# Squared-softplus attention with experts on 8 cores: one Softplus for Exp and Ln, reciprocal and Sqrt for the layernorm's rstd

## The chip, the cores and the metric

One Trainium2 chip, all 8 of its cores. One launch; the time is the device time of the slowest core, in microseconds. Every core runs the same program on other data: two cores share a batch element and take alternate blocks of 512 query rows of it. The cores do not talk to each other.

## The reference

One layer, with layernorm behind each residual add. `x` is 4 x 4096 x 1024, 16 heads of 64, 8 experts of 1024 x 1024, two chosen for each row.

```
qkv    = x @ w_qkv.T                       # q, k, v by head
p      = softplus(q k^T * 64**-0.5)        # softplus(s) = ln(1 + exp(s))
p      = (p * p) * causal
attn   = p / (sum_k p + 1e-9)
x      = layernorm(x + (attn @ v) @ w_proj.T + b_proj)
probs  = softmax(x @ router_w.T); top 2, weights normalized
x      = layernorm(x + sum over the 2 of (x @ W_e + prob_e) * weight_e)
layernorm(y) = (y - mean) / sqrt(var + 1e-5)
```

## The kernel before

**Tiling.** A core owns 2048 query rows, in four slots of 512 (`NSLOT`, `QS`). Slot 0 sees 1024 keys, slot 1 2048, slot 2 3072, slot 3 4096 (`ENV`). Keys go in groups of 128, and two groups make a *pair* (`PAIRS`: 4, 8, 12 and 16 pairs by slot). Heads go two at a time (`hp`, 8 of them).

**Stages.** First q is made for all heads (`qall`, in SBUF). Then comes the attention in 16 steps, `seq` (line 882 on): pass 0 goes over the 8 head pairs with slots 0 and 1 (96 pairs of key groups), pass 1 over the 8 head pairs with slots 2 and 3 (224 pairs). Beside the attention of one step, k and v of the next step are made from `x` (`kv_groups`); those of pass 0 are stored to DRAM and loaded again in pass 1. When pass 0's epilogues are done, the work of the first 1024 rows behind the attention (projection, layernorm, router, experts; `post_thunks(0)`) is cut into thunks that pass 1 runs beside its pairs, one heavy thunk in a pair. The last stage runs what is left of it and the same for the second 1024 rows.

**The pair loop.** All engines run in the order in which the program was written out; an instruction waits on semaphores, and what is behind it on its engine waits too. For each pair the order is: four score matmuls into `psS` (2048 f32 columns, four banks, one buffer), with a wait for the Exp of the pair before; the attention-times-V matmuls of the pair two back (`pop_av`, into `psA` and `psB`); two groups of k or v for the next step, as long as there are any (through `psK` and `psV` in turn, each emptied by a copy on DVE); one epilogue item (row sums, their reciprocals, stores of them to DRAM and broadcasts back, which POOL's queue issues); at most one heavy thunk. Then on ACT

- Exp from `psS` to `t_exp` (bf16, scale 0.125), behind the scores and the Ln of the pair before,
- Ln with bias 1 from `t_exp` to `spb` (bf16), behind the square of the pair before (`spb_user[0]`),

and on DVE the square `spb * spb` into one half of `pbb` (halves in turn, `par`), behind the attention-times-V matmuls of two pairs back; in the last four pairs of a slot a multiplication with the mask follows.

**Queues.** POOL's queue issues, in program order, the loads of `x` (`xkb`, two buffers), of the k and v weights (`wqK`), the expert weights (`qall` in pass 1, `ewh2` in the last stage), and the row-sum stores and broadcasts (`scr`, `bcb`). SP's queue issues the k and v stores and loads, the residual rows (`stream`) and results.

**Layernorm.** `mk_ln_batch` (line 591) makes mean, variance and rstd for 8 or 4 tiles of rows at once: five small DVE instructions for variance + 1e-5 in `lnv16`, then on ACT Ln and Exp with scale -0.5, which gives `lnr16`. It runs six times: three times inside pass 1, three times in the last stage. The router's `gating` uses Exp on ACT, once for each half of the rows.

In the profile all instructions have the line of the helper that replays them (L1066), so groups are told apart by their tiles.

Of the kernel before, what the change touches and what calls it, by code (L numbers as in the profile page):

```python
# [8 lines left out]
BF16 = mybir.dt.bfloat16  # L9
FP8 = mybir.dt.float8e4  # L10
AF = mybir.ActivationFunctionType
# [23 lines left out]
OFF_T = SB0 + 164096  # L35
OFF_SP = SB0 + 168192
# [28 lines left out]
def build_program(debug=DEBUG):  # L65
# [24 lines left out]
    A = nc.alloc_sbuf_tensor_at  # L90
# [10 lines left out]
    ewh2 = A("ewh2", [128, 8192], BF16, offset=OFF_WPT).ap()  # L101
    xq0 = A("xq0", [128, 8192], BF16, offset=OFF_T).ap()
    xq1 = A("xq1", [128, 8192], BF16, offset=OFF_ATTN).ap()
    t_exp = A("t_exp", [128, 2048], BF16, offset=OFF_T).ap()
    spb = A("spb", [128, 2048], BF16, offset=OFF_SP).ap()
    pbb = A("pbb", [128, 4096], BF16, offset=OFF_P).ap()
    bcb = A("bcb", [128, 512], BF16, offset=OFF_BC).ap()
    rsb2 = [A("rsb0", [128, 1024], F32, offset=OFF_RS).ap(),
# [17 lines left out]
    lnv16 = A("lnv16", [128, 16], F32, offset=OFF_LN16 + 128).ap()  # L126
    lnr16 = A("lnr16", [128, 16], F32, offset=OFF_LN16 + 192).ap()
# [13 lines left out]
    with contextlib.ExitStack() as ctx:  # L141
        En = ctx.enter_context
        psS = En(nc.psum_tensor("psS", [128, 2048], F32)).ap()
# [4 lines left out]
        sem = {n: En(nc.semaphore("s" + n)) for n in SEMN}  # L148

        def emit(e, method, *args, w=(), i=(), **kw):  # L150
            out = []
            for nm, n in i:
                ctr[nm] += n
                out.append(ctr[nm])
            recs[e].append((tuple(w), method, args, kw, tuple(i)))
            return out[0] if len(out) == 1 else (out or 0)
# [23 lines left out]
        def load_wpT_chunk(c):  # L180
# [6 lines left out]
             i=[("V", 1)])  # L187
# [45 lines left out]
        for hp in range(NHP):  # L233
            for qt in range(NSLOT):
# [10 lines left out]
                for c in range(8):  # L245
# [6 lines left out]
                    else:  # L252
# [6 lines left out]
                        w=wc,  # L259
                        i=([("T", 1)] if c == 7 else ()))  # L260
                col = 2048 * hp + 512 * qt
                sv = emit("s", "copy", qall[:, col:col + 512],
                          ps, w=[(sem["T"], lq)], i=[("S", 1)])
# [123 lines left out]
                    yield gV  # L387

        s_exp_prev = 0
        s_ln_prev = 0  # L390
        v_sq_prev = 0
        t_av_prev = ctr["T"]
        av_evac_prev = 0
# [132 lines left out]
        def post_thunks(half):  # L526
# [64 lines left out]
            def mk_ln_batch(which, c0, cnt=8):  # L591
                def f():
                    key = "stats" if which.startswith("ln1") else "stats2"
                    wts = [(sem["V"], st[(key, t)])
                           for t in range(c0, c0 + cnt)]
                    v2 = emit("v", "tensor_scalar", lnm16[:, c0:c0 + cnt],
                              lnm16[:, c0:c0 + cnt], 1.0 / D, None, ALU.mult,
                              w=wts, i=[("V", 1)])
                    v3 = emit("v", "tensor_scalar", lnq16[:, c0:c0 + cnt],
                              lnq16[:, c0:c0 + cnt], 1.0 / D, None, ALU.mult,  # L600
                              w=[(sem["V"], v2)], i=[("V", 1)])
                    v4 = emit("v", "tensor_tensor", lnv16[:, c0:c0 + cnt],
                              lnm16[:, c0:c0 + cnt], lnm16[:, c0:c0 + cnt],
                              ALU.mult, w=[(sem["V"], v3)], i=[("V", 1)])
                    v5 = emit("v", "tensor_tensor", lnv16[:, c0:c0 + cnt],
                              lnq16[:, c0:c0 + cnt], lnv16[:, c0:c0 + cnt],
                              ALU.subtract, w=[(sem["V"], v4)], i=[("V", 1)])
                    v5e = emit("v", "tensor_scalar", lnv16[:, c0:c0 + cnt],
                               lnv16[:, c0:c0 + cnt], 1e-5, None, ALU.add,
                               w=[(sem["V"], v5)], i=[("V", 1)])  # L610
                    sx = emit("s", "activation", lnr16[:, c0:c0 + cnt],
                              lnv16[:, c0:c0 + cnt], AF.Ln,
                              w=[(sem["V"], v5e)], i=[("S", 1)])
                    sy = emit("s", "activation", lnr16[:, c0:c0 + cnt],
                              lnr16[:, c0:c0 + cnt], AF.Exp, scale=-0.5,
                              w=[(sem["S"], sx)], i=[("S", 1)])
                    st[("rstd", which)] = sy
                return f

# [267 lines left out]
        spb_user = {0: 0, 1: 0}  # L887
        for si, (hp, p) in enumerate(seq):
# [3 lines left out]
            if si == 2:  # L892
                for t_ in range(8):
# [3 lines left out]
                        w=([(sem["T"], guard[7])] if t_ == 0 else ()),  # L897
                        i=[("LSTR", 16)])
# [9 lines left out]
            for slot in PASS_SLOTS[p]:  # L908
                npair = PAIRS[slot]
                for j in range(npair):  # L910
# [11 lines left out]
                    for kk in range(2):  # L922
                        kgi = 2 * j + kk
                        for h in range(2):
# [7 lines left out]
                                w=(wts if (kk == 0 and h == 0) else ()),  # L932
                                i=([("T", 1)] if (kk == 1 and h == 1) else ()))
# [37 lines left out]
                            v_cool[0] = 1  # L971
                    par = gpair[0] % 2
                    gpair[0] += 1
                    wexp = [(sem["T"], t_sc)]
                    if s_ln_prev:
                        wexp.append((sem["S"], s_ln_prev))
                    s_exp_prev = emit("s", "activation", t_exp,
                                      psS[:, 0:2048], AF.Exp,
                                      w=wexp, i=[("S", 1)], scale=0.125)
                    wln = [(sem["S"], s_exp_prev)]  # L980
                    if spb_user[0]:
                        wln.append((sem["V"], spb_user[0]))
                    s_ln_prev = emit("s", "activation", spb, t_exp, AF.Ln,
                                     w=wln, i=[("S", 1)], bias=1.0)
                    v_sq_raw = emit("v", "tensor_tensor",
                                    pbb[:, 2048 * par:2048 * par + 2048],
                                    spb, spb, ALU.mult,
                                    w=[(sem["S"], s_ln_prev),
                                       (sem["T"], t_av_prev)], i=[("V", 1)])
                    spb_user[0] = v_sq_raw  # L990
                    v_sq_prev = v_sq_raw
                    if j >= npair - 4:
                        vw = [(sem["V"], v_sq_raw)]
# [28 lines left out]
        if debug:  # L1022
            emit("g", "dma_start", dbg["attn"], attn,
                 w=[(sem["V"], ctr["V"]), (sem["T"], ctr["T"])],
                 i=[("DBG", 16)])
# [7 lines left out]
        for t_ in range(8, 16):  # L1033
            emit("y", "dma_start", stream_t[t_],
                 ap(d_xot, 1024 * 128 * t_, [[1024, 128], [1, 1024]]),
                 w=(w_s2 if t_ == 8 else ()), i=[("LSTR", 16)])
# [9 lines left out]
        if debug:  # L1046
            emit("g", "dma_start", dbg["h1fm"], h1fm,
                 w=[(sem["V"], ctr["V"])], i=[("DBG", 16)])
# [99 lines left out]
```

How the kernel before makes its waits and increments, by code:

```python
            def run(eng):  # L1058
                for waits, method, args, kw, incs in recs[key]:
                    for s, val in waits:
                        if val:
                            eng.wait_ge(s, val)
                    if method == "wait_ge":
                        eng.wait_ge(*args)
                        continue
                    instr = getattr(eng, method)(*args, **kw)
                    for nm, n in incs:
                        instr.then_inc(sem[nm], n)
```

## Time and profile before

| | us |
|---|---|
| median of 3 runs | 2113.99 |
| the three runs | 2046.49, 2114.13, 2113.99 |
| profiled execution, span of the slowest core (core 3) | 2040.2 |
| spans of the 8 cores in it | 2009.8 to 2040.2 |
| granted TensorE clock, median of each die | 0.887, 0.890 |

The profile is of one execution of its own; its span is the time from the first to the last instruction of a core, and it belongs beside the shortest of the three runs. Engines: PE is TensorE's matmul, PEld its weight load, DVE VectorE, ACT ScalarE, POOL GpSimd, SP SyncE. A busy PE counts the pipelined matmuls with modelled ends. PEclk is the granted share of TensorE's clock (1.0 is 2.4 GHz, 0.5 is 1.2 GHz), as a mean over a stretch. An idle time is put down to the semaphore that came last.

### The profile page before, as it was taken

What the parts mean: (1) busy time and instruction counts of PE and PEld (TensorE: products, weight loads), DVE (VectorE), ACT (ScalarE), POOL (GpSimd) and SP (SyncE); (2) the same over time, 40 slices, a digit from 0 to 9 for tenths busy, and PEclk for the clock granted to TensorE, in tenths of its full rate; (3) what the DMA queues carried; (4) which work ended last, traced back from release to release, by engine and by line L of the source; (5) the groups of instructions that cost most, each with busy time, mean ns of one, the idle gap of its engine ahead of it and who ended that gap; (6) DMA issues with size and microseconds to landing.
All of it is one profiled execution on the core that took longest, in us unless ns stands there. A gap on an engine that the chain in (4) does not pass through costs nothing.

```text
span 2040.2 us, 26095 instructions; the slowest of 8 cores (2009.8 to 2040.2 us)
## 1 busy us (share of the span) xinstructions
PE 1456.4 (71%) x7968; PEld 638.4 (31%) x7968; DVE 1155.7 (57%) x1524; ACT 1234.5 (61%) x687; POOL 245.5 (12%) x362
## 2 busy tenths in 40 slices
PE   1967666666777785758887887688884436599991
PEld 0433333333333232323433333234331112344440
DVE  0026757777666666655666555456667437444446
ACT  0229867888887979969788696597897720000000
POOL 1000111111111010020110200201100001022110
PEclk9978887888898989889999999899996758599995
DMA  9888677876875033281471833714300023144542
GB/s 159 111 120 129 106 154 127 127 114 105 139 119 79 1 66 55 42 119 22 81 101 28 114 57 59 107 22 81 50 1 6 0 72 119 22 77 70 82 63 82
DMA packets 146384, 162.47 MB, mean 80 GB/s; under 512 B 8784, under 2 KB 135888, under 8 KB 146128
## 3 DMA queue, kind: packets, MB, share of 16 engines
q0 software_dynamic: 137328, 128.10, 44.1%
q1 hardware_dynamic: 8928, 32.71, 4.4%
q8 instruction: 75, 1.23, 0.2%
q14 instruction: 53, 0.43, 0.1%
HBM read 269.65 MB, written 16.97 MB: 140 GB/s over the span
## 4 chain that ended last, share of the span: by engine, by line
PE 32%; ACT 28%; DMA 17%; DVE 11%; issue 10%; POOL 1%; DVEq 1%; ACTq 0%; SPq 0%; POOLq 0%
ACT spb L1066 14%; ACT t_exp L1066 14%; PE psK L1066 13%; PE psV L1066 11%; DMA xkb<-xkf 6%; PE psS L1066 4%; DVE pbb L1066 3%; DMA qall<-ew 3%; PE psA L1066 2%; DMA bcb<-scr 2%; DMA xq<-xqf 2%; PE psB L1066 2%; DMA scr<-rsb 2%; DVE rsb L1066 2%; DVE stream L1066 2%
## 5 line engine op out<-in xcount | busy, mean ns | idle before, releaser
L1066 ACT ACTIVATE t_exp<-psS 128x2048 bf16<-128x2048 f32 x320 | 600.7, 1877 | 225.2 <-PE psS L1066 202.5
L1066 ACT ACTIVATE spb<-t_exp 128x2048 bf16<-128x2048 bf16 x320 | 611.2, 1910 | 83.9 <-DVE pbb L1066 41.7
L1066 DVE TENSOR_TENSOR pbb<-spb 128x2048 bf16<-128x2048 bf16 x320 | 390.1, 1219 | 270.8 <-ACT spb L1066 254.1
L1066 PE MATMUL psS<-qall,kb 64*128 64x512 bf16 x1280 | 211.4, 408 | 217.8 <-ACT t_exp L1066 195.9
L1066 PE MATMUL psA<-pbb,vb 128*65 128x512 bf16 x640 | 272.2, 425 | 78.4 <-DVE vb L1066 31.3
L1066 PE MATMUL psB<-pbb,vb 128*65 128x512 bf16 x640 | 268.8, 420 | 0.0
L1066 ACT ACTIVATE lnr<-lnv 128x4 f32<-128x4 f32 (+1 forms) x6 | 1.2, 206 | 365.0 <-DVE lnv L1066 365.0
L1066 DVE SCALAR_TENSOR_TENSOR stream<-psK,gates,stream 128x512 f32<-128x512 f32 x128 | 95.8, 748 | 144.2 <-PE psK L1066 143.8
L1066 PE MATMUL psK<-qall,h1fm 128*128 128x512 bf16 x512 | 128.0, 395 | 53.4 <-DMA qall<-ew 39.8
L1066 DVE TENSOR_TENSOR pbb<-pbb,mkb 128x2048 bf16<-128x2048 bf16 x128 | 156.8, 1225 | 13.4 <-DVE pbb L1066 0.2
L1066 PEld LDWEIGHTS psA<-pbb,vb 128*65 128x65 bf16 x640 | 74.5, 116 | 275.1 <-issue 246.4
L1066 DVE SCALAR_TENSOR_TENSOR stream<-psV,gates,stream 128x512 f32<-128x512 f32 x128 | 95.7, 748 | 103.6 <-PE psV L1066 103.2
L1066 PEld LDWEIGHTS psS<-qall,kb 64*128 64x128 bf16 x1280 | 43.2, 95 | 339.5 <-issue 337.2
L1066 POOL DMA_DIRECT2D xkb<-xkf x64 | 57.3, 897 | 745.2 <-PE psK L1066 438.2
L1066 PE MATMUL psV<-qall,h1fm 128*128 128x512 bf16 x512 | 124.0, 386 | 12.5 <-DVE kb L1066 6.7
L1066 PE MATMUL psK<-ewh,h1fm 128*128 128x512 bf16 x512 | 122.6, 383 | 6.4 <-DVE g_t L1066 6.4
L1066 PE MATMUL psV<-ewh,h1fm 128*128 128x512 bf16 x512 | 121.2, 380 | 0.0
L1066 DVE CAST kb<-psK 128x512 bf16<-128x512 f32 x32 | 22.1, 692 | 160.6 <-PE psK L1066 160.3
L1066 PE MATMUL psK<-xkb,wqK 128*128 128x512 bf16 x256 | 77.9, 459 | 31.4 <-DMA xkb<-xkf 22.6
L1066 PE MATMUL psS<-xq,wqA 128*128 128x512 bf16 x256 | 62.2, 407 | 45.5 <-DMA xq<-xqf 41.5
L1066 PEld LDWEIGHTS psB<-pbb,vb 128*65 128x65 bf16 x640 | 76.3, 119 | 40.5 <-issue 12.3
L1066 PEld LDWEIGHTS psK<-qall,h1fm 128*128 128x128 bf16 x512 | 50.2, 100 | 116.9 <-issue 64.8
(90 smaller groups left out, 1421.7 us busy)
## 6 DMA issues: line engine op xcount, KB each, us to landing
xkb<-xkf POOLq DMA_DIRECT2D x64, 1024.0 KB, 11.9
qall<-ew POOLq DMA_DIRECT2D x64, 256.0 KB, 7.3
ewh<-ew POOLq DMA_DIRECT2D x64, 256.0 KB, 6.0
wqK<-wq POOLq DMA_DIRECT2D x16, 512.0 KB, 8.3
stream<-xot SPq DMA_DIRECT2D x16, 512.0 KB, 11.4
wqA<-wq POOLq DMA_DIRECT2D x8, 768.0 KB, 20.9
out<-stream SPq DMA_DIRECT2D x12, 512.0 KB, 2.6
kvs<-vb SPq DMA_DIRECT2D x8, 520.0 KB, 11.0
```

The lines of the kernel that those rows point to most:

```text
L1066: instr = getattr(eng, method)(*args, **kw)
```

## The change

Exp and Ln become one activation, Softplus with scale 0.125, straight from `psS` to `spb`. The room of `t_exp` becomes a second `spb`, and the two are used in turn (`par`): an activation waits for the square of two pairs back, no longer for the one before it. The next scores wait for this activation, as they waited for Exp. In `mk_ln_batch` Ln and Exp become a reciprocal on DVE and a Sqrt on ACT. The order of all other instructions stays as it was, on every engine and queue.

```diff
@@ -101,8 +101,8 @@
     ewh2 = A("ewh2", [128, 8192], BF16, offset=OFF_WPT).ap()
     xq0 = A("xq0", [128, 8192], BF16, offset=OFF_T).ap()
     xq1 = A("xq1", [128, 8192], BF16, offset=OFF_ATTN).ap()
-    t_exp = A("t_exp", [128, 2048], BF16, offset=OFF_T).ap()
-    spb = A("spb", [128, 2048], BF16, offset=OFF_SP).ap()
+    spb2 = [A("spb0", [128, 2048], BF16, offset=OFF_T).ap(),
+            A("spb1", [128, 2048], BF16, offset=OFF_SP).ap()]
     pbb = A("pbb", [128, 4096], BF16, offset=OFF_P).ap()
     bcb = A("bcb", [128, 512], BF16, offset=OFF_BC).ap()
     rsb2 = [A("rsb0", [128, 1024], F32, offset=OFF_RS).ap(),
@@ -387,7 +387,6 @@
                     yield gV
 
         s_exp_prev = 0
-        s_ln_prev = 0
         v_sq_prev = 0
         t_av_prev = ctr["T"]
         av_evac_prev = 0
@@ -608,12 +607,12 @@
                     v5e = emit("v", "tensor_scalar", lnv16[:, c0:c0 + cnt],
                                lnv16[:, c0:c0 + cnt], 1e-5, None, ALU.add,
                                w=[(sem["V"], v5)], i=[("V", 1)])
-                    sx = emit("s", "activation", lnr16[:, c0:c0 + cnt],
-                              lnv16[:, c0:c0 + cnt], AF.Ln,
-                              w=[(sem["V"], v5e)], i=[("S", 1)])
+                    v5r = emit("v", "reciprocal", lnv16[:, c0:c0 + cnt],
+                               lnv16[:, c0:c0 + cnt],
+                               w=[(sem["V"], v5e)], i=[("V", 1)])
                     sy = emit("s", "activation", lnr16[:, c0:c0 + cnt],
-                              lnr16[:, c0:c0 + cnt], AF.Exp, scale=-0.5,
-                              w=[(sem["S"], sx)], i=[("S", 1)])
+                              lnv16[:, c0:c0 + cnt], AF.Sqrt,
+                              w=[(sem["V"], v5r)], i=[("S", 1)])
                     st[("rstd", which)] = sy
                 return f
 
@@ -971,23 +970,19 @@
                             v_cool[0] = 1
                     par = gpair[0] % 2
                     gpair[0] += 1
+                    spb = spb2[par]
                     wexp = [(sem["T"], t_sc)]
-                    if s_ln_prev:
-                        wexp.append((sem["S"], s_ln_prev))
-                    s_exp_prev = emit("s", "activation", t_exp,
-                                      psS[:, 0:2048], AF.Exp,
+                    if spb_user[par]:
+                        wexp.append((sem["V"], spb_user[par]))
+                    s_exp_prev = emit("s", "activation", spb,
+                                      psS[:, 0:2048], AF.Softplus,
                                       w=wexp, i=[("S", 1)], scale=0.125)
-                    wln = [(sem["S"], s_exp_prev)]
-                    if spb_user[0]:
-                        wln.append((sem["V"], spb_user[0]))
-                    s_ln_prev = emit("s", "activation", spb, t_exp, AF.Ln,
-                                     w=wln, i=[("S", 1)], bias=1.0)
                     v_sq_raw = emit("v", "tensor_tensor",
                                     pbb[:, 2048 * par:2048 * par + 2048],
                                     spb, spb, ALU.mult,
-                                    w=[(sem["S"], s_ln_prev),
+                                    w=[(sem["S"], s_exp_prev),
                                        (sem["T"], t_av_prev)], i=[("V", 1)])
-                    spb_user[0] = v_sq_raw
+                    spb_user[par] = v_sq_raw
                     v_sq_prev = v_sq_raw
                     if j >= npair - 4:
                         vw = [(sem["V"], v_sq_raw)]
```

## Rows read from the trace of the kernel before

**Rows 1.** The page: the span, then busy time, share and instructions of each engine.
```profile
span 2040.2 us, 26095 instructions; the slowest of 8 cores (2009.8 to 2040.2 us)
...
PE 1456.4 (71%) x7968; PEld 638.4 (31%) x7968; DVE 1155.7 (57%) x1524; ACT 1234.5 (61%) x687; POOL 245.5 (12%) x362
```

**Rows 2.** The page, costliest groups: busy us, mean ns | idle before, releaser.
```profile
L1066 ACT ACTIVATE t_exp<-psS 128x2048 bf16<-128x2048 f32 x320 | 600.7, 1877 | 225.2 <-PE psS L1066 202.5
L1066 ACT ACTIVATE spb<-t_exp 128x2048 bf16<-128x2048 bf16 x320 | 611.2, 1910 | 83.9 <-DVE pbb L1066 41.7
```

**Rows 3.** Busy time by stretch: its bounds, length, PE, PEld, DVE, ACT, POOL, PEclk, DMA share, GB/s.
```profile
140.50:591.10 450.60, 309.77 (x2044) 147.44 (x2044) 309.93 (x413) 363.56 (x193) 68.23 (x101) 0.86 0.77 124
591.10:1645.70 1054.60, 779.34 (x4204) 323.13 (x4204) 639.42 (x796) 849.42 (x455) 107.17 (x160) 0.91 0.36 56
...
1034.80:1099.20 64.40, 51.54 (x251) 19.83 (x249) 38.06 (x39) 60.57 (x33) 2.81 (x4) 1.00 0.33 51
...
1645.70:2040.20 394.50, 284.92 (x1300) 129.89 (x1300) 196.99 (x291) 1.50 (x7) 52.36 (x76) 0.83 0.37 76
```

**Rows 4.** Waits of ACT in pass 0: who, for whom, us, times, longest.
```profile
ACT t_exp L1066 <- PE psS L1066: 81.1, 15, 32.2
ACT spb L1066 <- DVE pbb L1066: 19.6, 21, 2.2
```

**Rows 5.** Waits of ACT in pass 1, same columns.
```profile
ACT t_exp L1066 <- PE psS L1066: 121.4, 57, 14.9
ACT spb L1066 <- DVE pbb L1066: 22.1, 21, 3.7
```

**Rows 6.** Waits of all engines over the whole span, same columns.
```profile
ACT spb L1066 <- DVE pbb L1066: 41.7, 42, 3.7
...
PE psK L1066 <- DMA qall<-ew: 39.8, 4, 14.6
```

**Rows 7.** Timeline of a pair in pass 1: start, length, engine, instruction [idle before].
```profile
957.07 1.88 ACT L1066 ACTIVATE t_exp<-psS 128x2048 bf16<-128x2048 f32 x1
...
959.19 0.61 PE L1066 MATMUL psS<-qall,kb 64*128 64x512 bf16 x4 [0.71 <-ACT t_exp L1066]
...
959.73 0.41 PE L1066 MATMUL psA<-pbb,vb 128*65 128x512 bf16 x1
...
960.62 1.89 PE L1066 MATMUL psK<-qall,h1fm 128*128 128x512 bf16 x8
961.09 1.88 ACT L1066 ACTIVATE t_exp<-psS 128x2048 bf16<-128x2048 f32 x1
```

**Rows 8.** Timeline, a pair in which ACT waited for scores.
```profile
349.93 0.60 PE L1066 MATMUL psS<-qall,kb 64*128 64x512 bf16 x4
...
350.69 1.88 ACT L1066 ACTIVATE t_exp<-psS 128x2048 bf16<-128x2048 f32 x1 [1.81 <-PE psS L1066]
```

**Rows 9.** Timeline, an expert thunk and the scores behind it.
```profile
996.61 1.89 PE L1066 MATMUL psK<-qall,h1fm 128*128 128x512 bf16 x8 [0.37 <-DVE vb L1066]
...
998.43 0.60 PE L1066 MATMUL psS<-qall,kb 64*128 64x512 bf16 x4
```

**Rows 10.** Timeline, DVE in a masked pair.
```profile
1091.22 1.22 DVE L1066 TENSOR_TENSOR pbb<-spb 128x2048 bf16<-128x2048 bf16 x1 [0.81 <-ACT spb L1066]
...
1093.69 0.74 DVE L1066 SCALAR_TENSOR_TENSOR stream<-psK,gates,stream 128x512 f32<-128x512 f32 x1
```

**Rows 11.** Busy time by stretch, one head pair of pass 0.
```profile
433.60:488.30 54.70, 37.94 (x257) 18.15 (x258) 40.21 (x54) 45.66 (x25) 8.57 (x13) 0.91 0.74 111
```

**Rows 12.** The chain of waits in order of time: start, length, what.
```profile
470.85 17.17 DMA xkb<-xkf
```

**Rows 13.** Instruction groups by form, small ones: busy us, mean ns | idle before.
```profile
L1066 ACT ACT_TABLE_LOAD x1 | 1.3, 1283 | 45.6 <-PE psS L1066 45.6
...
L1066 ACT ACTIVATE lnr<-lnv 128x4 f32<-128x4 f32 x4 | 0.8, 206 | 275.6 <-DVE lnv L1066 275.6
...
L1066 DVE RECIPROCAL g_rd<-g_rd 128x8 f32<-128x8 f32 x4 | 0.8, 203 | 0.4
```

## The prediction

> **What bounds the kernel now.** I read the busy shares first [rows 1]. ACT has 1234.5 us of work in a span of 2040.2 us, more than half of the span, and nearly all of it is two groups, Exp (`t_exp`, 600.7 us) and Ln (`spb`, 611.2 us) [rows 2]. An average over stages proves nothing, so the table by stage came next [rows 3]: from 140.5 us on, pass 0 (96 pairs of key groups) 450.6 us, pass 1 (224 pairs) 1054.6 us, and the last stage 394.5 us. In pass 1 ACT is busy 849 of 1055 us and PE 779; in the last stage ACT is busy 1.5 us, so nothing that this change takes off ACT can shorten that stage or the first.
>
> The waits of ACT tell how many pairs it really limits. In pass 0 its Exp waited for scores 15 times and its Ln for a free `spb` 21 times [rows 4], which leaves 60 of 96 pairs in which ACT ran without a wait; in pass 1 it is 57 and 21 [rows 5], which leaves 146 of 224. Those 206 pairs are the ones the change can shorten. The timeline of such a pair is regular [rows 7]: Exp starts at 957.07 and the next at 961.09, 4.02 us for 1.88 + 1.91 us of work. PE, behind it, has its scores done and sits still until Exp frees `psS`.
>
> **What a pair costs when Ln is gone.** Three limits are left, and each comes from a row.
> - The loop over the one `psS` buffer. Exp that starts at 957.07 ends at 958.95, the scores of the next pair start 0.24 us later [rows 7], and where ACT waits for scores, Exp starts 0.76 us after the first score matmul (349.93 to 350.69) [rows 8]. With one activation of 1.88 us that is 0.24 + 0.76 + 1.88 = 2.88 us. Before, the scores were made during Ln; now nothing covers them, so ACT idles about 1 us in each pair.
> - PE. Scores to the attention-times-V matmuls 0.54 us, these 0.89 us [rows 7], an expert thunk to the next scores 1.82 us (996.61 to 998.43) [rows 9]: 3.25 us. One whole stretch of 16 such pairs says the same: 64.4 us long, PE busy 51.5 us, that is 3.22 a pair [rows 3].
> - DVE. In a masked pair square, mask and expert add run from 1091.22 to 1094.43, 3.21 us [rows 10]; without the mask it is square and expert add alone. So DVE does not go past PE, but comes level with it where there is a mask.
>
> A Softplus is not in this trace. Below I bound it by Exp from `psS` (1877 ns) and by Ln with its bias (1910 ns) [rows 2]; it reads f32 from `psS`, writes bf16 and has no bias, so I take 1877. The far end is two such passes with a table load for each, 2 x (1.88 + 1.28) = 6.32 us; it is a rival below.
>
> **The sum.** *Pass 1*: 146 pairs. Most hold one thunk and go from 4.03 to 3.25 us; those with key and value groups but no thunk save between 0.45 and 1.15, so I take 0.76 for all: 146 x 0.76 = 111 us. The bounds are half of it (56, where transfers come late) and 146 x 1.15 = 168. The pairs that ACT already waits in are limited by PE or by a transfer, and I give them nothing.
>
> *Pass 0*: 60 pairs, at most 60 x 1.15 = 69 us, at least nothing. Here another chain runs beside ACT. From one head pair's first key group to the next lie 54.7 us (433.6 to 488.3), in which DVE is busy 40.2 us, DMA for 74%, and the last 17.2 us are one load of `xkb` [rows 11, 12]. That load stands on POOL's queue behind the row-sum stores and broadcasts of the pair before it, each of which waits for DVE and for a landing. Faster pairs bring the start of the load forward by a few us, but its 17 us stay. I take half of the bound, 35 us.
>
> *Table loads*: the trace has one, 1283 ns [rows 13]. With Sqrt for the layernorm beside Softplus and the router's Exp, the order on ACT (Softplus, Sqrt, Softplus, Exp, Softplus, Sqrt, Softplus, Sqrt, Softplus, then Sqrt, Exp, Sqrt in the last stage) needs 11 more if no two of them share a table, 14 us, and only 9, 12 us, if Softplus and Exp share one. The load stands behind the semaphore wait, as the first one did behind its 45.6 us [rows 13], so none is hidden under the wait; I count 12 us, with 4 as the lower bound, if only the three of the last stage are seen. The reciprocal on DVE (203 ns) takes the place of an Ln on ACT (206 ns) [rows 13] on the same chain: nothing, for six of them. The Trainium skill (ScalarE: Activation LUTs, What ACT_TABLE_LOAD costs) puts a switch at about 2.66 us with its drain. By it 11 switches would cost 29 us, and the sum would end 17 us higher; this trace has only the load itself, and I stay with it.
>
> *The second result buffer*: the 42 waits of Ln for `spb`, 41.7 us in all [rows 6], lie in pairs that I have given nothing. An activation now waits for the square two pairs back, which has been done for over 2 us, so this wait should vanish, but PE or DVE is what is late there. Nothing is moved on SP's or POOL's queue.
>
> Together 111 + 35 - 12 = 134 us. The profiled execution spans 2040.2 us and the shortest of the three runs is 2046.5, 6.3 us around the span; 2046.5 - 134 = 1912, said as **1910 us**. The median of the runs shown, 2114, comes from two runs that are 3.3% longer than the profiled one; on an execution of that kind the same sum ends near 1910 x 1.033 = 1973, and the range keeps that inside.
>
> **Rivals.**
> 1. *The loop alone decides.* If PE's and DVE's work fits under 2.88 us in nearly all of the 206 pairs, the gain is 206 x 1.15 - 12 = 225 us and the time 1821. For it: DVE waits less for ACT, so its casts free `psK` and `psV` sooner. Against it: PE's own 3.22 us in the thunk stretches.
> 2. *The feeds decide.* Loads of `xkb`, expert weights, row sums and broadcasts stand in one order on POOL's queue. PE already waited 39.8 us for expert weights, four times, up to 14.6 us [rows 6], and pass 0 has its 17 us load. If each stretch gained is given back at the next load, pass 0 brings nothing and pass 1 half or less: a gain of 44 us or under, 2003 to 2046, about 2020. Against it: DMA's share in pass 1 is 0.36, and an expert group's weights may start eight thunks ahead.
> 3. *Softplus is not one pass* (the other side). If an activation takes x, the pair takes 1.0 + x, and above x = 3.03 us it is slower than the 4.03 of today. At 6.32 us, 206 pairs lose 3.3 us each, 680 us, and the time is above 2720. Against it: Ln is a function of the same kind, and it ran as 320 instructions of 1910 ns with one table load in the whole program [rows 2, 13]. The Trainium skill (ScalarE: Activation LUTs, Same chain, other wiring) says of Ln that AWS's "multipass" form is two table sets and two full activations over one output. By that rule Softplus could be split as well; this trace shows Ln unsplit, and no row shows Softplus.
>
> **Chances.** The forecast (1850 to 1980, longer executions included) 0.66, the loop alone 0.14, the feeds 0.14, more than one pass 0.06. A measurement of this kernel tells about 2%, 41 us, from no change: the first two cases are faster by more, of the third 0.04 is, the fourth is slower. So faster 0.84, same 0.10, slower 0.06. From 1815 (the loop alone at 1821) to 1990 (1973 and the best of the feeds) leaves out 0.06 and most of the 0.14.
>
> **What would show it.** The profile after should have 320 Softplus of 1877 to 1910 ns, no `t_exp`, ACT busy near 635 us, and spacings of 3.2 to 3.4 us between activations in the thunk stretches, with PE rather than ACT busy throughout (PE's granted clock 1.00, the level of 2.4 GHz, as in 1034.8 to 1099.2 now [rows 3]). Pass 1 should last about 945 us, pass 0 about 415, the last stage 395 to 400. PE's waits for the activation should be left only in pairs without a thunk. The sum fails in pass 0 if the spacing of the first key groups stays at 54.7 us or drops under 49; it fails in pass 1 if thunk pairs stay above 3.7 us, or if waits for expert weights grow well past 40 us; and the whole of it fails if an activation lasts longer than 3 us.

## The result and the profile after

| | before | after |
|---|---|---|
| runs, us | 2046.49, 2114.13, 2113.99, 2046.04 | 1944.29, 2064.13, 1938.95, 1934.38 |
| median of the runs | 2080.24 | 1941.62 |
| profiled execution, span | 2040.2 | 1942.6 |

The ratio is 0.9483, 95% interval 0.9451 to 0.9516: 5.2% faster, about 106 us. The two runs of 2114 and the one of 2064 had a lower clock on a die and are left out of the ratio. Forecast were 1910 us and a gain of 134.

The page of the changed kernel, its span, busy times and two groups (the columns are those of [rows 1, 2]):

```profile
span 1942.6 us, 25017 instructions; the slowest of 8 cores (1907.7 to 1942.6 us)
...
PE 1410.1 (73%) x7839; PEld 630.0 (32%) x7968; DVE 1145.9 (59%) x1530; ACT 636.5 (33%) x372; POOL 245.5 (13%) x362
...
L1061 ACT ACTIVATE spb<-psS 128x2048 bf16<-128x2048 f32 x320 | 600.6, 1877 | 787.9 <-PE psS L1061 648.0
...
L1061 ACT ACT_TABLE_LOAD x12 | 15.4, 1283 | 444.0 <-DVE lnv L1061 363.7
```

320 Softplus of 1877 ns stand where [rows 2] had 640 activations. ACT's 1234.5 us [rows 1] are 636.5 now, and it waits 648 us for scores. There are 12 table loads instead of one. PE, at 73%, is the busiest engine, as it was before (71% [rows 1]).

Busy time by stretch, columns as in [rows 3]: pass 0, pass 1, the last stage.

```profile
143.90:592.80 448.90, 296.45 (x2008) 146.25 (x2040) 305.53 (x413) 180.15 (x97) 68.24 (x101) 0.87 0.78 124
592.80:1544.90 952.10, 747.37 (x4142) 315.39 (x4208) 635.35 (x802) 431.58 (x236) 107.18 (x160) 0.93 0.40 62
1544.90:1942.60 397.70, 283.75 (x1276) 129.94 (x1300) 195.66 (x293) 4.72 (x7) 52.34 (x76) 0.83 0.37 75
```

Beside [rows 3], pass 0 went from 450.6 to 448.9 us, pass 1 from 1054.6 to 952.1, the last stage from 394.5 to 397.7. So nearly the whole gain is pass 1's 102.5 us. Pass 0, in which ACT's work was halved as well (363.6 to 180.2 us), gave 1.7. The slowest core is another one now (core 2, before it was core 3); from the first activation to the 97th, the mean over all eight cores is 449 us before (440 to 457) and 442 after (431 to 453), so pass 0's gain is 7 us in the mean, and core by core it lies between a loss of 13 and a gain of 19. From there to the last activation's end the means are 1044 and 946 us.

The starts of the activations on these two cores tell where the time went, spacing by spacing. In pass 1 the 147 spacings that were under 4.1 us before lost 104.5 us together, 0.71 each, and the other 76 grew by 2. In pass 0 the 64 that were under 4.1 us lost 17.9 us, and the other 32 grew by 16.3: what those pairs gained was given back at the pairs that wait.

The timeline of thunk pairs in pass 1 (core 2), the counterpart of [rows 7]:

```profile
1168.25 1.88 ACT L1061 ACTIVATE spb<-psS 128x2048 bf16<-128x2048 f32 x1 [1.37 <-PE psS L1061]
...
1168.91 1.89 PE L1061 MATMUL psV<-qall,h1fm 128*128 128x512 bf16 x7
...
1170.73 0.61 PE L1061 MATMUL psS<-qall,kb 64*128 64x512 bf16 x4
...
1171.27 0.40 PE L1061 MATMUL psA<-pbb,vb 128*65 128x512 bf16 x1
...
1171.49 1.88 ACT L1061 ACTIVATE spb<-psS 128x2048 bf16<-128x2048 f32 x1 [1.37 <-PE psS L1061]
...
1172.15 1.89 PE L1061 MATMUL psK<-qall,h1fm 128*128 128x512 bf16 x8
1172.96 1.23 DVE L1061 TENSOR_TENSOR pbb<-pbb,mkb 128x2048 bf16<-128x2048 bf16 x1
...
1173.98 0.60 PE L1061 MATMUL psS<-qall,kb 64*128 64x512 bf16 x4
...
1174.74 1.88 ACT L1061 ACTIVATE spb<-psS 128x2048 bf16<-128x2048 f32 x1 [1.37 <-PE psS L1061]
```

Spacing 3.24 and 3.25 us, unmasked and masked, where [rows 7] has 4.02. PE has no idle time ahead of the scores; ACT waits 1.37 us for them each time. The scores at 1170.73 follow the thunk, not the activation, which ended at 1170.13. A pair without a thunk, in pass 0:

```profile
423.90 1.88 ACT L1061 ACTIVATE spb<-psS 128x2048 bf16<-128x2048 f32 x1 [1.01 <-DVE pbb L1061]
...
426.03 0.61 PE L1061 MATMUL psS<-qall,kb 64*128 64x512 bf16 x4 [0.90 <-ACT spb L1061]
...
426.79 1.88 ACT L1061 ACTIVATE spb<-psS 128x2048 bf16<-128x2048 f32 x1 [1.01 <-PE psS L1061]
```

Here the scores wait 0.90 us for the activation, ACT 1.01 us for the scores, and the spacing is 2.89 us: the loop over `psS`.

The chain of waits of one step of pass 0, counterpart of [rows 12]:

```profile
453.99 8.29 DMA scr<-rsb
...
463.58 4.27 DMA bcb<-scr
...
467.94 0.44 DVE attn L1061
...
471.18 16.24 DMA xkb<-xkf
...
488.04 2.34 PE psK L1061 x5
```

One step still takes 55.4 us (first key group 432.60 to 488.04; 54.7 before [rows 11]). Over the whole of pass 0 ACT's share of the chain fell from 19% to 2%, but in the step of [rows 11] no activation was on it before either. Behind the work on PE and DVE it is now a row-sum store (8.29 us for 2 KB), a broadcast (4.27), the multiplication on DVE, the issue of the second broadcast, and the load of `xkb` (16.24). PE's waits for this load in pass 0 (who, for whom, us, times, longest), before and after:

```profile
PE psK L1066 <- DMA xkb<-xkf: 13.2, 5, 3.7
PE psV L1066 <- DMA xkb<-xkf: 13.0, 2, 12.3
```

```profile
PE psK L1061 <- DMA xkb<-xkf: 43.5, 7, 9.2
PE psV L1061 <- DMA xkb<-xkf: 17.4, 5, 7.5
```

They went from 26 to 61 us: PE comes to the load earlier, and the load lands no earlier in the step.

### The profile page after: what moved, and what is told of

It reads as the page before. It is cut to its first block, busy times and chain, and to the rows that moved or that the text cites. A ratio compares the mean times of both kernels' runs of the same rounds, so it can differ in the third digit from the quotient of the medians.

```text
span 1942.6 us, 25017 instructions; the slowest of 8 cores (1907.7 to 1942.6 us)
## 1 busy us (share of the span) xinstructions
PE 1410.1 (73%) x7839; PEld 630.0 (32%) x7968; DVE 1145.9 (59%) x1530; ACT 636.5 (33%) x372; POOL 245.5 (13%) x362
## 4 chain that ended last, share of the span: by engine, by line
PE 47%; DMA 23%; DVE 13%; issue 10%; ACT 5%; POOL 1%; DVEq 1%; SPq 0%; POOLq 0%; ACTq 0%
PE psK L1061 17%; PE psV L1061 15%; DMA xkb<-xkf 9%; PE psS L1061 7%; DMA scr<-rsb 5%; PE psA L1061 4%; DVE pbb L1061 4%; ACT spb L1061 4%; PE psB L1061 3%; DMA bcb<-scr 3%; DMA qall<-ew 3%; DVE rsb L1061 2%; DMA xq<-xqf 2%; DMA wqA<-wq 1%; DVE stream L1061 1%
## 5 line engine op out<-in xcount | busy, mean ns | idle before, releaser
L1061 ACT ACTIVATE spb<-psS 128x2048 bf16<-128x2048 f32 x320 | 600.6, 1877 | 787.9 <-PE psS L1061 648.0
L1061 DVE TENSOR_TENSOR pbb<-spb 128x2048 bf16<-128x2048 bf16 x320 | 388.6, 1214 | 35.6 <-ACT spb L1061 35.5
L1061 PE MATMUL psA<-pbb,vb 128*65 128x512 bf16 x640 | 258.6, 404 | 101.7 <-DVE vb L1061 47.1
L1061 PE MATMUL psS<-qall,kb 64*128 64x512 bf16 x1280 | 207.4, 403 | 100.4 <-ACT spb L1061 92.0
L1061 PE MATMUL psB<-pbb,vb 128*65 128x512 bf16 x640 | 251.6, 393 | 0.0
L1061 DVE SCALAR_TENSOR_TENSOR stream<-psK,gates,stream 128x512 f32<-128x512 f32 x128 | 95.8, 748 | 163.6 <-PE psK L1061 163.1
L1061 DVE SCALAR_TENSOR_TENSOR stream<-psV,gates,stream 128x512 f32<-128x512 f32 x128 | 95.8, 748 | 131.8 <-PE psV L1061 131.2
L1061 PEld LDWEIGHTS psA<-pbb,vb 128*65 128x65 bf16 x640 | 72.2, 113 | 290.6 <-issue 259.6
L1061 DVE TENSOR_TENSOR pbb<-pbb,mkb 128x2048 bf16<-128x2048 bf16 x128 | 156.8, 1225 | 13.4 <-DVE pbb L1061 0.2
L1061 ACT ACT_TABLE_LOAD x12 | 15.4, 1283 | 444.0 <-DVE lnv L1061 363.7
L1061 PE MATMUL psK<-qall,h1fm 128*128 128x512 bf16 x492 | 127.4, 401 | 39.2 <-DMA qall<-ew 26.4
L1061 POOL DMA_DIRECT2D xkb<-xkf x64 | 57.3, 897 | 672.5 <-PE psK L1061 410.3
L1061 DVE CAST kb<-psK 128x512 bf16<-128x512 f32 x32 | 22.1, 691 | 200.2 <-PE psK L1061 200.0
L1061 PE MATMUL psV<-qall,h1fm 128*128 128x512 bf16 x486 | 118.0, 381 | 15.4 <-DVE vb L1061 10.0
L1061 PE MATMUL psK<-ewh,h1fm 128*128 128x512 bf16 x500 | 121.4, 383 | 8.3 <-DVE g_t L1061 7.7
L1061 PE MATMUL psV<-ewh,h1fm 128*128 128x512 bf16 x503 | 120.4, 380 | 0.5
L1061 PE MATMUL psK<-xkb,wqK 128*128 128x512 bf16 x232 | 72.8, 466 | 60.9 <-DMA xkb<-xkf 51.6
L1061 PEld LDWEIGHTS psS<-qall,kb 64*128 64x128 bf16 x1280 | 39.9, 95 | 213.3 <-issue 210.1
L1061 PE MATMUL psS<-xq,wqA 128*128 128x512 bf16 x251 | 62.1, 409 | 49.1 <-DMA xq<-xqf 41.4
L1061 PE MATMUL psV<-wqK,xkb 128*128 128x128 bf16 x1024 | 85.9, 232 | 1.9 <-DVE kb L1061 1.0
L1061 PEld LDWEIGHTS psB<-pbb,vb 128*65 128x65 bf16 x640 | 73.4, 115 | 35.9 <-issue 4.5
L1061 PE MATMUL psV<-xkb,wqK 128*128 128x512 bf16 x231 | 62.4, 414 | 30.4 <-DMA xkb<-xkf 28.9
```

The source lines that it names most:

```text
L1061: instr = getattr(eng, method)(*args, **kw)
```

## The experiments

The ratios are against the kernel before, run beside each on the same chip. L1066, L1061 and so on are the one helper line of each kernel.

**e1: two loads earlier on POOL's queue, in the changed kernel.**

```diff
     (start of a step)
+    load_wq_usage(8 + si + 2, kv_tlast[seq[si]])     # was: when the groups run out
     (last v group of an x tile)
     if tc + 2 in tcs: load_xk(p, hp, tc + 2)
+    elif si + 1 < len(seq): load_xk(npp, nhp, bi + (0 if npp == 0 else 4))
```

> The changed kernel, with two things moved ahead on POOL's queue: the k and v weights of the step after next are asked for at the start of a step, and its first x loads as soon as their buffers' last matmul is known, that is ahead of the row-sum broadcasts. Theory A (pass 0 is paced by a chain in POOL's order: stores of row sums, landing 8.3 us, broadcast, DVE, broadcast, weights, then 16 us of x load): the load starts some 7 us earlier and lands in 9 to 11 us, so a step of pass 0 goes from 55 to 48 or 49 us, pass 0 from 449 to 395-405 us, and the total from about 1939 to 1885-1900. Theory B (pass 0 is limited by DMA bandwidth, busy 78%, or by DVE, busy 40 of 55 us, whatever the order): no more than 5 to 10 us, 1930 or above.

Measured: 0.9676 (0.9627 to 0.9726), about 1971 us, slower than the changed kernel. Pass 0 took 444 us, where theory A wanted 395 to 405, and pass 1 984. What took the load's place on the chain stands in the waits, here of the changed kernel and of e1 over the whole span (who, for whom, us, times, longest), and in e1's chain:

```profile
DVE attn L1061 <- DMA bcb<-scr: 47.3, 24, 9.0
```

```profile
DVE attn L1063 <- DMA bcb<-scr: 130.4, 29, 9.7
```

```profile
454.80 8.17 DMA bcb<-scr
...
508.86 8.24 DMA bcb<-scr
```

The broadcast of 64 KB now stood behind the 1 MB load and landed after 8.2 us instead of 4.27, with DVE standing still for it: 130 us of waiting against 47 (61 against 24 in pass 0, 54 against 10 in pass 1). PE's waits for x loads in pass 0 did fall, from 61 to 20 us, so one wait was traded for the other. A step of 54.1 us again (454.80 to 508.86). Theory A falls as I had put it; moving one of the two makes the other one late. Theory B is not shown by it either, since what DVE waited for was a broadcast.

**e2: the same move in the kernel before.** (Same diff.)

> The kernel before (Exp and Ln) with the same two moves on POOL's queue. Theory A: here ACT stands close behind the chain (12 pairs x 4.03 = 48.4 us of the 55 us step), so a step gets at most 4 to 6 us shorter: 2046 to 2005-2020, less than the move brings to the changed kernel. Theory B: nothing, 2040 or above. If the move brings as much here as there, the chain was not what took pass 0's share of the Softplus gain.

Measured: 1.0388 (1.0326 to 1.0450), some 79 us slower; pass 0 481.6 us, pass 1 1088.2. A miss for both theories: neither had a loss. DVE's waits for the broadcast were 133 us here and 46 in the kernel before. With e1, it says that the broadcast's landing weighs on either kernel.

**e3: Softplus alone, rstd by Ln and Exp as before.**

```diff
-    v5r = emit("v", "reciprocal", lnv16, lnv16, ...); sy = emit("s", "activation", lnr16, lnv16, AF.Sqrt, ...)
+    sx = emit("s", "activation", lnr16, lnv16, AF.Ln, ...); sy = emit("s", "activation", lnr16, lnr16, AF.Exp, scale=-0.5, ...)
```

> The Softplus part alone: the layernorm's rstd is Ln and Exp again. Theory A (the whole gain is Softplus; a switch of table costs about its 1.28 us where it stands): 10 or so table loads instead of 12, the time within 5 us of the changed kernel, about 1937. Rival (the Sqrt's switches cost 2.7 us each or more, and hold up DVE): 10 to 20 us faster than the changed kernel, 1920-1930.

Measured: 0.9494 (0.9437 to 0.9551), beside 0.9483 the same, with 10 table loads instead of 12. Softplus, with its second buffer, is the whole gain. The interval is too wide to price two loads.

**e8: the layernorm's part alone, Exp and Ln kept in the attention.** (The diff of e3 backwards, in the kernel before.)

> The kernel before with the layernorm's part of the change alone (reciprocal on DVE and Sqrt on ACT; Exp and Ln stay in the attention). Prediction's step: about 9 table loads more at 1.28 us, each where ACT is the bound or DVE waits for ACT, so 8 to 14 us slower than before, 2050 to 2060. Rival (a load costs 2.7 us each with what stands around it): 20 to 26 us slower.

Measured: 1.0066 (1.0040 to 1.0092), 8 to 19 us slower, 13.5 in the middle, for 9 table loads more:

```profile
L1066 ACT ACT_TABLE_LOAD x10 | 12.8, 1283 | 429.3 <-DVE lnv L1066 349.0 <-PE psS L1066 46.0 <-DVE logit L1066 34.3
```

That is 1.5 us a load, 0.9 to 2.1 by the interval, in line with the 1.28 us of one load and below the rival's 2.7.

**e4: one result buffer.**

```diff
-    spb = spb2[par] ... wexp.append((sem["V"], spb_user[par])) ... spb_user[par] = v_sq_raw
+    spb = spb2[0]   ... wexp.append((sem["V"], spb_user[0]))   ... spb_user[0] = v_sq_raw
```

> The changed kernel with one result buffer: an activation waits for the square of the pair before. The prediction gave the second buffer nothing. Theory A: it gave too little. In a thunk pair the square stands on DVE behind the expert add, which ends 1.05 us after the thunk's matmuls; then twice the spacing must hold 3.25 + 1.05 + 1.25 + 1.88 + 0.24 = 7.67 us, so 3.83 us a pair instead of 3.25; a pair without a thunk goes to 1.88 + 0.17 + 1.22 + 0.07 = 3.34 instead of 2.85. Some 100 and 60 pairs of pass 1: +58 and +27 us, and nothing in pass 0 while the x load paces it: about 2020. Rival (as predicted, the square is done in time): within 10 us of 1939.

Measured: 1.0058 (1.0039 to 1.0077), about 2049 us: without the second buffer, Softplus gains nothing. Its ACT row and three activations of the timeline:

```profile
L1061 ACT ACTIVATE spb<-psS 128x2048 bf16<-128x2048 f32 x320 | 600.6, 1877 | 910.1 <-DVE pbb L1061 831.6 <-PE psS L1061 29.6 <-PE psB L1061 29.2
```

```profile
1071.45 1.88 ACT L1061 ACTIVATE spb<-psS 128x2048 bf16<-128x2048 f32 x1 [2.78 <-DVE pbb L1061]
1072.51 0.75 DVE L1061 SCALAR_TENSOR_TENSOR stream<-psK,gates,stream 128x512 f32<-128x512 f32 x1 [1.16 <-PE psK L1061]
...
1073.50 1.22 DVE L1061 TENSOR_TENSOR pbb<-spb 128x2048 bf16<-128x2048 bf16 x1 [0.23 <-ACT spb L1061]
...
1074.81 1.88 ACT L1061 ACTIVATE spb<-psS 128x2048 bf16<-128x2048 f32 x1 [1.49 <-DVE pbb L1061]
...
1076.96 0.75 DVE L1061 SCALAR_TENSOR_TENSOR stream<-psV,gates,stream 128x512 f32<-128x512 f32 x1 [2.24 <-PE psV L1061]
...
1077.63 1.21 DVE L1061 TENSOR_TENSOR pbb<-spb 128x2048 bf16<-128x2048 bf16 x1
...
1078.94 1.88 ACT L1061 ACTIVATE spb<-psS 128x2048 bf16<-128x2048 f32 x1 [2.25 <-DVE pbb L1061]
```

Spacings of 3.36 and 4.13 us take turns, 7.49 for two pairs where theory A had 7.67, and ACT waits 831.6 us for the square. The chain is the one it named: thunk, expert add (ends 1077.71), square (1078.84), activation. The total is still a miss, 29 us above the 2020 expected: pass 1 lost 93 us to the changed kernel where 85 were expected (1045.4 against 952.1), and pass 0, where nothing was expected, 18 (467.0 against 448.9).

**e5: the moves of e1, and each broadcast two pairs ahead of its multiplication.**

```diff
-    epi_q: bc(s2) = two broadcasts, then attn * bcb, for s2 = 2*pa, 2*pa + 1
+    epi_q: broadcasts(2*pa); nothing; multiply(2*pa) + broadcasts(2*pa + 1); nothing; multiply(2*pa + 1)
```

> The changed kernel with the two earlier loads of e1, and each row-sum broadcast asked for two pairs ahead of the multiplication that reads it, so that DVE does not stand still until it lands. Theory C (pass 0 is paced by whichever of the two stands behind the other on POOL's queue: the x load behind the broadcasts, or, in e1, the broadcast behind the x load with DVE waiting for it): with both out of the way a step of pass 0 is left to DVE's 40 us and PE's 37 us and takes 44 to 48 us, pass 0 360 to 395 us instead of 449, the total 1850 to 1890. Theory B (DMA bandwidth): pass 0 stays at 440 or more and the total at 1930 or more, since the bytes are the same.

Measured: 0.9603 (0.9571 to 0.9634), about 1962 us; pass 0 457.2 us. A miss. The issues of the broadcast (KB each, median us from issue to landing), in the changed kernel and in e5:

```profile
bcb<-scr POOLq DMA_DIRECT2D x64, 64.0 KB, 2.8
```

```profile
bcb<-scr POOLq DMA_DIRECT2D x64, 64.0 KB, 9.2
```

The distance of two pairs, 5.8 us, does not cover a landing that became 9.2 us, and there are two in a row, since they share one buffer: DVE waited 135 us for broadcasts, 87.5 of them in pass 0. The edit also makes the epilogue 12 items a head pair instead of 9, and the thunks of pass 1 wait for all of pass 0's, so here and in e6 they begin three pairs later.

**e6: the later multiplication alone.** (The second half of e5.)

> The changed kernel with the later multiplications alone, the x load where it was, behind the broadcasts. Theory C: the load now stands behind a broadcast that waits one pair longer, so pass 0 gets longer by up to 3 us a step or stays: 1935 to 1965. If the wait of DVE for the broadcast was what paced pass 0 by itself, pass 0 gets shorter by 4 us a step or more, and the total falls below 1915.

Measured: 0.9630 (0.9611 to 0.9649), about 1968 us; pass 0 463.5 us. As expected of the chain, three microseconds outside the range: the load of `xkb` waits for the broadcast, which waits a pair longer, and PE waited 104 us for x loads in pass 0 where it had waited 61. In the mean over the cores pass 0 is 448 us against 442, and most of the loss lies in pass 1 (962 against 946), where PE's waits for expert weights were 47 us against 26. DVE's wait alone was not the pace.

**e7: no stores, no broadcasts.** The multiplication reads a constant; the attention is not normalized.

```diff
-    lg_scr[p_] = emit("g", "dma_start", ap(d_scr, ...), rsb[...], ...)
-    lg2 = emit("g", "dma_start", bcb[64 * h:64 * h + 64, :], ap(d_scr, ...), ...)
     v_apply_last = emit("v", "tensor_tensor", attn, attn, bcb, ALU.mult, ...)   # bcb set once
```

> The changed kernel without the row sums' way through DRAM: neither the stores nor the broadcasts are issued, and the multiplication reads a constant (the attention is not normalized). The x load stays where it was. Theory C: the load is asked for in the last pair of a step without a backlog, some 3 us earlier, but still takes 14 to 16 us beside its neighbours, and DVE never waits: a step of 47 to 50 us, pass 0 380 to 405 us, the total 1870 to 1900. Theory B: the bytes saved are few (64 broadcasts of 64 KB, 64 stores of 2 KB), so pass 0 stays within 15 us of 449.

Measured: 0.9039 (0.9009 to 0.9068), 1847 us; busy time of pass 0 and pass 1:

```profile
139.10:535.00 395.90, 282.90 (x2040) 140.12 (x2040) 304.27 (x413) 180.19 (x96) 38.71 (x45) 0.94 0.86 138
535.00:1461.60 926.60, 742.22 (x4208) 311.96 (x4208) 634.04 (x802) 431.59 (x236) 73.17 (x96) 0.94 0.40 61
```

Pass 0 is 53 us shorter than in the changed kernel, pass 1 some 25, and the last stage 13. DMA's share in pass 0 rose to 0.86, so its bandwidth was not the limit at 0.78: theory B falls. Not by bytes, then, but by the time of their round trip through DRAM, the row sums set the pace. The total is 23 us below the range, because pass 1 and the last stage gained as well. PE's granted clock in pass 0 rose from 0.87 to 0.94 and its busy time fell by 13.6 us; how much of the 53 us is the clock's, once PE waits less, is not told apart.

**e9: row sums kept on the core, in the changed kernel.** It computes all that the reference does, without the round trip; the reciprocals are in bf16. The epilogue has 6 items a head pair instead of 9, so the thunks of pass 1 begin three pairs earlier; e7 kept the 9.

```diff
-    reciprocal(rsb) in place; 4 stores to DRAM; 4 broadcasts to bcb; attn * bcb
+    reciprocal(rsb) -> bcb (bf16)
+    matmul psK or psV <- sel2[s2 % 2] (0/1, 128x128) x bcb; attn * psK or psV
```

> The changed kernel with the row sums kept on the core: the reciprocals go to bf16, one matmul with a 0/1 matrix spreads them over the partitions into the spare bank, and the multiplication reads that. No stores, no broadcasts; 32 matmuls and 32 multiplications that read the bank (0.27 us longer each) instead. Theory C (the round trip of the row sums through DRAM, among the big loads, is what sets pass 0's pace): as without the broadcast, pass 0 380 to 405 us, pass 1 920 to 935, the total 1845 to 1870. Against it would be a pass 0 of 435 us or more, if what helped there was only that DVE and PE had less to wait for in a kernel that does not normalize.

**e10: the same in the kernel before.**

> The kernel before (Exp and Ln) with the same row sums on the core. Theory C: pass 0 is then left to ACT, 12 pairs of 4.03 us and a few waits, 50 to 52 us a step, so 400 to 420 us instead of 450, pass 1 1020 to 1040, the total 1975 to 2005. Against e9 Softplus would then bring 15 to 35 us in pass 0, as the prediction had it, and 95 to 110 in pass 1. If pass 0 is as short here as in e9, ACT was never its second limit, and the prediction's half of the bound had no ground at all.

Measured: e9 0.9164 (0.9136 to 0.9192), 1868 us, the fastest that computes everything; e10 0.9910 (0.9886 to 0.9934), 2019 us. Busy time by stretch, pass 0 and pass 1 of e9, then of e10:

```profile
136.80:534.50 397.70, 280.64 (x2022) 141.50 (x2054) 310.13 (x414) 180.19 (x96) 38.71 (x45) 0.94 0.89 137
534.50:1482.40 947.90, 751.11 (x4156) 316.63 (x4224) 638.98 (x801) 431.59 (x236) 73.21 (x96) 0.93 0.39 60
```

```profile
136.30:585.00 448.70, 306.49 (x2057) 146.19 (x2058) 313.73 (x413) 363.58 (x192) 38.72 (x45) 0.88 0.75 124
585.00:1630.70 1045.70, 776.53 (x4223) 321.06 (x4221) 644.68 (x796) 849.52 (x455) 73.24 (x96) 0.92 0.34 53
```

| pass 0, us | row sums through DRAM | row sums on the core |
|---|---|---|
| Exp and Ln | 450.6 | 448.7 |
| Softplus | 448.9 | 397.7 |

This settles pass 0. It had two limits of nearly the same length, ACT's pairs and the round trip. Taking away either alone brings 2 us; taking away both brings 53 (in the mean over the eight cores 7 for Softplus, 4 for the round trip, and 54 for both). Softplus brings 51 us in pass 0 on top of e10, more than the 15 to 35 expected, because e10 itself came out slower than its range: with Exp and Ln a step stayed at 55 us, not 50 to 52, because the five pairs or so of a step that hold key groups or row-sum copies are mostly 4.5 to 6.9 us apart beside the 4.03 us ones. Pass 1 of e9 is 21 us longer than e7's (14 in the mean over the cores): it holds the matmuls, multiplications of 692 ns instead of 423, and the waits around them, which were not priced one by one.

**e11: e9 with the earlier loads of e1.**

> e9 with the two earlier loads of e1. Theory C: e1 lost because the broadcasts then stood behind a 1 MB load; with no broadcasts there is nothing to stand behind it, and the first x load of a step is in time already, so 0 to 15 us faster than e9. If the early load itself does the harm (buffers, order of the weights), it is 20 us or more slower than e9, as e1 was against the changed kernel.

Measured: 0.9277 (0.9255 to 0.9299), 1889 us, 21 us slower than e9: the rival. Pass 0 is the same (400.5 us), pass 1 is 14 us longer (962.1; 21 in the mean over the cores). PE's waits for expert weights in e9 and in e11:

```profile
PE psK L1057 <- DMA qall<-ew: 20.7, 4, 6.5
```

```profile
PE psK L1059 <- DMA qall<-ew: 46.4, 6, 17.4
```

26 us more. The likely reason is that a load that waits in POOL's order for its buffer holds back the expert weights behind it. So some of e1's 32 us in pass 1 may be of this kind and not the broadcast's; but e1's own wait for expert weights was 26.9 us, as in the changed kernel (26.4), and DVE's waits for broadcasts in its pass 1 were 54 us against 10, which speaks for the broadcast there. The weights asked for earlier and the x loads were not tried apart.

## Why the prediction was right in sum and wrong in pass 0

- *One pass of 1877 ns.* Right to the nanosecond, and the rival of several passes fell: 320 instructions, and table loads only where the function changes.
- *Three limits of a pair.* The loop, forecast at 2.88 us, is 2.89; the thunk pair, forecast at 3.25 by PE, is 3.25, masked or not. The rival of the loop alone could only have won where there are no thunks.
- *Pass 1.* 111 us less 8 or so for table loads was forecast, 102.5 came. Not only the product was right: 146 pairs with 0.76 us each were forecast, and 147 spacings lost 0.71 each.
- *Pass 0, the step that failed.* "I take half of the bound, 35 us": 1.7 us came (7 in the mean over the cores), and the sign of failure that it had named, a spacing of the first key groups that stays at 54.7 us, is what is seen. The prediction saw the chain (stores, broadcasts, load) and then split the difference between its two ends. The chain was as long as the step: 54.7 us before and 55.4 after, where it is made up of PE's and DVE's work on two x tiles, 19 us (432.60 to 451.5), the store's landing, a broadcast, the issue of the other and the load. What failed in it is the sentence "Faster pairs bring the start of the load forward by a few us": the load started some 37 us into the step before and 39 after, and over the pass PE waited 35 us longer for it. What lies off the loop of a chain brings nothing until the chain is cut (e9). The second rival, that the feeds decide, was right for pass 0 and wrong for pass 1, where the wait for expert weights fell from 39.8 [rows 6] to 26.4 us.
- *Table loads.* 11 more, as worked out, no two functions sharing a table. The loads cost 1.5 us each (e8) against the 1.1 us that 12 us for 11 of them came to. By the 2.66 us a switch that the Trainium skill gives (ScalarE: Activation LUTs, What ACT_TABLE_LOAD costs) an estimate for e8 is 24 us. The interval of e8 ends at 19, so the measured time does not agree with that here.
- *The second buffer.* It was priced by the wait that it removes, 41.7 us in pairs "that I have given nothing", and its worth in the new loop was left out: 2.88 and 3.25 us hold only with it. Without it there is no gain at all (e4), so the gain hangs on a term that the prediction put at nothing.
- *The sum.* 111 + 35 - 12 = 134 against 103 + 2, with 3 lost in the last stage and 3 ahead of the attention, 98 between the two profiled spans and 106 between the runs. The last two terms compare different cores; in the mean over the cores they are 2.5 and 1. The 33 us of pass 0 are the miss. It stayed inside the range because pass 0 was a quarter of the sum: without that term the same sum gives 2046.5 - 99 = 1947 us, beside the 1939 of the runs.

## What to carry to other kernels

Where a stage has a chain whose round is as long as the stage's step, work taken off another engine brings next to nothing there, however busy that engine was: give such a stage zero, or cut the chain first. Look for the engine on the chain of that very stage before it is given a share of the gain. When an intermediate result goes away, look at what its buffer decoupled: the result buffers that were enough before can be what decides after. Small transfers that something waits for do not belong among big loads, neither behind them nor ahead of them; keep them on the core if a matmul can do it.

## What the runs showed of the hardware

How long a small transfer takes to land hangs on whether a load that its queue issued ahead of it is still in flight. In the changed kernel a store of 2 KB took 8.3 us in the median, and the one of the chain above, issued 2 us behind a 1 MB load, 8.29. The four stores at the end of pass 1, with no load in flight, took 1.6 us:

```profile
scr<-rsb POOLq DMA_DIRECT2D x4, 2.0 KB, 1.6
```

In e1 two of the four broadcasts of a step stand behind a 1 MB load and two do not. The issues of one step, at 453 to 456 us and at 464 to 466 (KB each, median us to landing):

```profile
xkb<-xkf POOLq DMA_DIRECT2D x1, 1024.0 KB, 9.0
bcb<-scr POOLq DMA_DIRECT2D x2, 64.0 KB, 8.1
...
bcb<-scr POOLq DMA_DIRECT2D x2, 64.0 KB, 2.6
```

Over e1's pass 0 the 14 broadcasts with a load in flight took 8.1 us in the median (7.5 to 9.7), the 14 others 2.5 (2.5 to 2.8).

Softplus from PSUM took the same 1877 ns as Exp. A load of the activation table was 1283 ns each of the 12 times, and the activation that needed it began within 0.02 us of its end in the two switches around a layernorm of pass 1 (751.48 to 754.29 us).
